# First sequence's statistics and centring ahead of the weight scales, waits for small inputs at their first users

**Profiler page.** How to read it: one execution, slowest core, us unless ns; L and a number is a source line. 1 busy time by engine, 2 the same in 40 slices (tenths; PEclk the granted TensorE clock), 3 DMA queues, 4 the chain that set the end, 5 groups by cost and what they waited for, 6 DMA issues and landing times.

```text
span 642.3 us, 19815 instructions
## 1 busy us (share of the span) xinstructions
PE 581.8 (91%) x6645; PEld 396.7 (62%) x6645; DVE 488.5 (76%) x1488; ACT 412.2 (64%) x1080; POOL 319.8 (50%) x349
## 2 busy tenths in 40 slices
PE   1889999898999989996795999999999999999996
PEld 0456555555655555554473777777777777776664
DVE  2578878787887878775773787878878888766798
ACT  2799989898998989895431344434444334434983
POOL 2000027170725435271762266666666667655996
PEclk9999999999999999998797999999999999999999
DMA  5221414233332415130263366677666666632994
GB/s 132 43 73 32 124 47 154 64 117 89 117 109 96 129 44 162 51 108 27 100 216 113 107 193 195 188 205 195 198 191 189 203 196 198 192 116 88 299 288 148
DMA packets 70438, 88.89 MB, mean 138 GB/s; under 512 B 14859, under 2 KB 41255, under 8 KB 70375
## 3 DMA queue, kind: packets, MB, share of 16 engines
q1 hardware_dynamic: 61287, 69.32, 37.5%
q0 software_dynamic: 9088, 18.76, 8.7%
HBM read 53.80 MB, written 30.05 MB: 131 GB/s over the span
## 4 chain that ended last, share of the span: by engine, by line
PE 51%; DVE 18%; ACT 12%; issue 8%; POOL 6%; DMA 2%; SPq 1%; DVEq 0%; ACTq 0%; POOLq 0%
PE bank L599 16%; PE bank L611 16%; POOL sent_rows L884 5%; ACT probs L681 4%; PE bank L458 4%; DVE x_all L1324 3%; DVE zf L938 3%; PE bank L589 3%; PE bank L465 3%; DVE qkT L980 2%; DVE hT L1222 2%; PE bank L488 2%; PE bank L480 2%; ACT qk L715 2%; ACT z L693 2%
## 5 line engine op out<-in xcount | busy, mean ns | idle before, releaser
L819 ACT ACTIVATE hT<-bank 128x512 f16<-128x512 f32 x220 | 129.8, 597 | 168.3 <-PE bank L599 156.6
L884 POOL DMA_INDIRECT sent_rows<-z,row_u x128 | 124.0, 969 | 213.8 <-DVE row_u L1094 175.2
L896 POOL DMA_INDIRECT out_rows<-y,dest x156 | 149.3, 957 | 96.2 <-DVE y L1227 57.6
L1222 DVE SCALAR_TENSOR_TENSOR hT<-bank,hT 128x512 f16<-128x512 f32 x220 | 141.9, 684 | 27.8 <-ACT hT L819 27.7
L681 ACT ACTIVATE probs<-bank 128x384 f32<-128x384 f32 x256 | 110.4, 485 | 2.4 <-PE bank L467 1.6
L611 PE MATMUL bank<-w_in,hT 128*128 128x128 f16 x1872 | 110.7, 219 | 0.0
L599 PE MATMUL bank<-xsT,w_in 128*128 128x512 f16 x468 | 108.7, 382 | 1.1 <-DVE xsT L1238 1.1
L611 PEld LDWEIGHTS bank<-w_in,hT 128*128 128x128 f16 x1872 | 106.2, 98 | 0.2
L599 PEld LDWEIGHTS bank<-xsT,w_in 128*128 128x128 f16 x468 | 44.5, 99 | 48.3 <-issue 1.6
L458 PE MATMUL bank<-mask_low,mask_scale 128*128 128x256 f16 x256 | 49.8, 276 | 7.5 <-DVE qkT L980 7.0
L480 PE MATMUL bank<-probs,vx 128*32 128x256 f32 x512 | 56.4, 389 | 0.0
(11 more groups left out here) (164 smaller groups left out, 950.1 us busy)
## 6 DMA issues: line engine op xcount, KB each, us to landing
w_in<-w_parts SPq DMA_DIRECT2D x39, 320.0 KB
xs<-sent_rows SPq DMA_DIRECT2D x39, 260.0 KB
w_in<-w_parts SPq DMA_DIRECT2D x39, 256.0 KB, 3.1
got<-out_rows SPq DMA_DIRECT2D x32, 256.0 KB, 4.0
x_all<-in_L_attn_x_dram SPq DMA_DIRECT2D x32, 128.0 KB, 3.1
nT_all<-nT SPq DMA_DIRECT2D x32, 128.0 KB, 2.3
out_dram<-x_all SPq DMA_DIRECT2D x16, 256.0 KB, 3.1
w_parts<-w_in SPq DMA_DIRECT2D x8, 320.0 KB, 3.2
```

The source lines that it names most:

```text
L819: nc.scalar.activation(hT[u][:, 0, c, :], bank[c][:, :], ACT.Relu).then_inc(h_done, 1)
L884: nc.gpsimd.indirect_dma_start(out=sent_rows, out_offset=bass.IndirectOffsetOnAxis(ap=row_u[u][:, t, k:k + 1], axis=0), in_=z[g % ZG][:, t ...
L896: nc.gpsimd.indirect_dma_start(out=out_rows, out_offset=bass.IndirectOffsetOnAxis(ap=dest[u][:, t:t + 1], axis=0), in_=y[u][:, t, :], in_o ...
L1222: nc.vector.scalar_tensor_tensor(hT[u][:, 1, c, :], bank[c][:, :], 0.0, hT[u][:, 0, c, :], ALU.max, ALU.subtract).then_inc(h_low_done, 1)
```

**Starting point.**

| what | before |
|---|---|
| median of 3 runs | 644.77 us (644.25 to 645.04) |
| the profiled execution's own time | 644.12 us |
| its span in the trace | 642.3 us |
| busy PE / DVE / ACT / POOL | 581.8 / 488.5 / 412.2 / 319.8 us |
| mean granted TensorE clock | 0.985 |

**Reference program.**

```python
x = L0_attn_x                                   # (32, 256, 128)
x = x + attn(layernorm(x), ln_w, ln_b, w_qkv, w_out)
x = x + ffn(layernorm(x), norm_weight, router_w, sw1, sb1, sw2, sb2, ew1, eb1, ew2, eb2)

def attn(...):
    xn = (x - mu) * rsqrt(var + LN_EPS) * ln_w + ln_b
    q, k, v = split(xn @ w_qkv)                 # 8 heads of 8
    q, k = l2norm(q), l2norm(k)
    attn = softmax(where(causal, 8.0 * q @ k.T, min))
    return (attn @ v) @ w_out

def ffn(...):
    normed = hidden * rsqrt(var + 1e-08) * norm_weight
    shared = relu(normed @ sw1 + sb1) @ sw2 + sb2
    probs = sigmoid(flat @ router_w.T)          # top 2 of 8, weights normed to 1
    return shared + sum over the chosen experts of w * (relu(flat @ ew1[e] + eb1[e]) @ ew2[e] + eb2[e])
```

**Patch.** The waits of PE and ACT for the small inputs and for `router_ready`, which stood ahead of the rounds, stand at the first instruction that reads them. DVE does the statistics, the aggregation and the centring of sequence 0 behind the wait for the constants and ahead of the wait for the small inputs and the scales; the rounds leave these three out for sequence 0.

```diff
             def qkv(s):                                  # PE
                 pe.wait_ge(xnT_done, s + 1)
+                if s == 0:
+                    pe.wait_ge(w_small, SMALL)
...
             def route(s, u):                             # PE
                 pe.wait_ge(nT_done, s + 1)
+                if s == 0:
+                    pe.wait_ge(router_ready, 1)
...
-            pe.wait_ge(w_small, SMALL)
             pe.wait_ge(consts, CONSTS)
-            pe.wait_ge(router_ready, 1)
             rounds(pe, body, count=NSEQ + 5)
...
                 if part == 0:                            # ACT, split_high
                     act.wait_ge(raw_in[u], (n // 2 + 1) * RAW)
+                    if n == 0:
+                        act.wait_ge(router_ready, 1)
...
             def scale_transposed(s):                     # ACT
                 act.wait_ge(xT_psum, s + 1)
+                if s == 0:
+                    act.wait_ge(w_small, SMALL)
...
-            act.wait_ge(w_small, SMALL)
             act.wait_ge(consts, CONSTS)
-            act.wait_ge(router_ready, 1)
             rounds(act, body)
...
                 for s, u in at(2):                       # DVE, the rounds
-                    centre_a(s)
+                    if s > 0:
+                        centre_a(s)
...
                 for s, u in at(1):
-                    statistics_a(s, u)
+                    if s > 0:
+                        statistics_a(s, u)
...
                 for s, u in at(1):
-                    aggregate(s, bn_a, mv_a, bn_a_done, mv_a_done)
+                    if s > 0:
+                        aggregate(s, bn_a, mv_a, bn_a_done, mv_a_done)
...
             dve.wait_ge(consts, CONSTS)
+            statistics_a(0, 0)
+            aggregate(0, bn_a, mv_a, bn_a_done, mv_a_done)
+            centre_a(0)
             dve.wait_ge(w_small, SMALL)
```

**Forecast.** The prediction took the first 15 us as a serial start-up in which engines wait for the last small input. Starting the lengths 3.4 us earlier gave 644.8 - 3.4 = 641.4 us, 639.9 to 643.4 for 8 in 10.

**After the run.** New time over old: 0.9947, so faster.

The changed kernel takes 641.67 us (median of 12 runs) where the kernel before took 645.77 us (median of 12). The ratio is 0.9947, with a 95% interval from 0.9925 to 0.9968: 3.4 us less, between 2.1 and 4.8. The two medians themselves are 4.1 us apart, inside that interval. The two profiled executions, with spans of 642.3 and 639.7 us, are 2.6 us apart.

The account below looks back on a forecast made before the run.

Parts of the forecast that it names:

- Constants at 5.4 us, transposes at 7.6, the scaled copy of the transposed tokens not held up by the small inputs: Start-up, first sequence: statistics start at 5.4 us, centring ends near 7.6, transposes run 7.6 to 8.3, scaled copy's inputs ready at 8.0.
- The lengths at 11.7 us, held by the scales and the second sequence's centring: First sequence's lengths on VectorE start at about 11.7 us, where they started at 15.13: 3.4 us earlier.
- From there the order is the old one, and I expect it shifted whole.: After the first lengths: order unchanged, most of the 3.4 us shift reaches the end, giving 641.4 us.
- Weight split near 14.7 us, some tenths may be lost.: Shared weight split moves from 18.07 to near 14.7 us; its loads should have landed, but could take back some tenths.
- The strongest way to slower: earlier work draws as much throttling again, 646.5 us.: TensorE clock, granted 0.91 in the 60 us before 340: as much throttling again ends near 646.5 us; slower by over 0.2%: 0.04.

**Why the prediction was right, and where a step missed.**

The prediction was 641.4 us (639.9 to 643.4), from a gain of 3.4 us; measured were 641.67 us and 3.4 us by the ratio (0.9947, 0.9925 to 0.9968). It started from 644.8 us, the median of three runs, where twelve runs of the kernel before have 645.77. That the time came out 0.3 us from the forecast is in part luck: the start was taken 1.0 us too low, and the two medians are 4.1 us apart and not 3.4.

**The main cause.** The kernel is 3.4 us faster because VectorE centres the first sequence in the time in which it had waited for the last small input, and TensorE may transpose it at once, since its waits for the small inputs and scales no longer stand ahead of its rounds. From the first of VectorE's scale operations, which the last small input releases, to the lengths of the first sequence (the sums of squares that norm q and k) the kernel took 7.13 us before and 3.41 us after, a gain of 3.72 us. Both halves are needed, as the runs show that undid one each. With the waits moved and VectorE's order as before, nothing was gained (ratio 1.0004; 7.12 us from first scale to first lengths). With VectorE's new order and TensorE's waits back at the head, half was left (1.84 us at that place, ratio 0.9972). With only the statistics ahead and the centring behind the scales, 1.44 us was left there (ratio 0.9988, interval 0.9966 to 1.0010, not told apart from no change). The Trainium skill says in "DMA: Bandwidth & Descriptors", under "Rules for kernel authors", that a transfer overlaps with compute when it is issued early and its semaphore waited on late. This trace agrees, with 3.72 us for moving work ahead of one such wait.

**Constants at 5.4 us, transposes at 7.6, the scaled copy of the transposed tokens not held up by the small inputs.** Right: statistics at 5.41, transposes at 7.59, the scaled copy at 8.29, behind the landing at 7.95.

**The lengths at 11.7 us, held by the scales and the second sequence's centring.** The mechanism was right, and the term was mis-sized by 0.34 us: they started at 11.36. I had taken 9.6 us as the start of the second statistics and 2.1 us up to the end of the centring, with the hop from VectorE to TensorE (9.53 to 11.71) in it, but the lengths stand on VectorE itself and need no hop. It was 9.48 us and 1.88 us.

**"From there the order is the old one, and I expect it shifted whole."** This step failed. Of 3.77 us in the profile, 2.56 us were left from 355 us on. Three things took some back (a drift of -0.08 us and +0.23 us, most of it near 306 us, make up the rest of the sum: 3.77 - 0.66 - 0.08 - 0.30 + 0.23 - 0.40 = 2.56):

1. 0.7 us by TensorE's level around the first softmax. Two products of 128x256 take 0.63 us on the slow level and 0.39 us on the fast one. The kernel before was fast by 22.7 us; the changed one, further in its work, was still slow at 21.5 us, where eight products of probabilities and v took 1.10 us and not 0.66. From the transposes of the third sequence to these products the gain fell from 3.78 to 3.16 us. In a second profile of it the same products took 1.10 us again. With idle products on TensorE (added ones that nobody reads, from the start of the kernel on), which had it fast in the changed kernel when the softmax ran, the gain at the third sequence's squares of q and k was 3.77 us and not 3.11. And with TensorE's waits back at the head, TensorE was fast by 19.9 us and nothing was lost on the way from the first lengths to that place (2.26 us ahead at both). The slow level of the start costs more than this change could show: the same idle products in the kernel before brought that place forward by about 2.2 us. The Trainium skill says in "TensorE: Matmul & The Clock Gate", under "What's actually happening", that the throttled state is the default one and activity releases it; both traces agree, equal products took 0.63 us at the start and 0.39 us later.
2. 0.3 us at 149 us, where ScalarE idles 0.49 and not 0.21 us ahead of one copy. Every kernel with ScalarE's moved waits has it, also the one in which only waits were moved and the one with TensorE's waits back at the head. The reason behind it stays open.
3. 0.4 us at 350 us, where TensorE comes out of an idle stretch of 5.8 us on the slow level and twelve products took 4.44 us where they had taken 4.04, since the fast level came 3.4 us behind their start and not 2.6.

**The 0.3 us by which the start was undersized and the losses behind it pull in opposite directions.** That 3.4 us forecast and 3.4 us by the ratio agree to a tenth is luck: two errors offset each other in part, and the interval is 2.7 us wide. One profile against one gives 2.6 us, inside the interval of 2.1 to 4.8 us.

**Weight split near 14.7 us, some tenths may be lost.** It ran at 14.34 us without idle time. In the second profile of the changed kernel, where the first scale started 0.36 us earlier, ScalarE did idle 0.47 us for its transfer, ahead of 14.51 us, and the squares of the next sequence were not held up by it (16.75 us, 4.13 us ahead of the kernel before). In these profiles the loads are now close to the chain, but not on it.

**The strongest way to slower: earlier work draws as much throttling again, 646.5 us.** It did not happen in the profiles: the mean granted clock is 0.985 in both. Single executions do take such a time: two of the twelve of the changed kernel took 647.65 and 646.62 us at a mean granted clock of 0.975 and 0.978. But the unchanged kernel has them too, as 650.66 and 652.03 us at 0.972 and 0.971 in a later set of 22, so they are no mark of the change. Still the kind was right, for the only losses with a known reason are the level of TensorE at two starts. It showed most where idle products had been added. With the idle products in the changed kernel, the gain was 3.5 us at 350 us and 1.9 us five microseconds later, since the first twelve products of the block stage took 5.30 us; by time this kernel (0.9938, 0.9918 to 0.9959) can't be told from the changed one without them.

**What to carry to other kernels.**

Look at what an engine does between its wait for the last small input and the first operation that feeds the others: work whose own inputs are there can stand ahead of that wait, but only if the consumer's waits move along and the whole link up to the consumer moves (the short centring was worth more than the longer statistics). Price such a gain at the first operation where another chain takes over on the same engine, not at the full length of the wait. And where a start or a restart is reached earlier, allow some tenths for TensorE's slow level, which need not end earlier with the work: in the changed kernel it took back 0.7 and 0.4 us, in the kernel with TensorE's waits at the head next to nothing at either place. The level then has to be read from the lengths of products in the trace.

**What the runs showed of the hardware.**

- TensorE can leave the slow level late although it is hardly idle: in the changed kernel PE was busy in 5.87 us of the 6 from 15.5 to 21.5 us, with equal products at 0.61 to 0.63 us throughout, and was fast by 23.7 us (eight transposes in 0.62 us, where 1.01 us is slow).
- It can also fall back early: with idle products at the start it had the fast level at 13 us (transposes of 0.41 us), was idle for stretches of 0.9 to 1.3 us, and is granted 0.50 in 15 to 18 us. The kernel before with idle products had like idle stretches and kept the fast level. Without any idle products, the kernel with the centring behind the scales was fast at 19.6 us (0.39 us for two mask products) and granted 0.50 from 23 to 26 us, with no idle stretch over 0.6 us in between.
- The granted clock in the records reads 1.00 for the first 21 us of the plain kernels, where lengths of equal products show the slow level (0.63 and not 0.39 us). The level at the start is read from the lengths.
- The landing of the last small input (read where the first scale starts) varied from 7.58 to 8.00 us between executions of like starts, and moves all that hangs on the scales; two single profiles can't be compared to some tenths without taking it out.
